# Attention with row sums taken over four key tiles in place of two, at four places of a group

### What does this kernel compute?

```python
qkv = x @ w_qkv.T + b_qkv
...
q = apply_rope(q, 0)
k = apply_rope(k, 0)
k = jnp.repeat(k, GROUP, axis=1)          # GROUP = 4
v = jnp.repeat(v, GROUP, axis=1)
scores = jnp.einsum('bhqd,bhkd->bhqk', q, k) / math.sqrt(HEAD_DIM)
scores = jnp.where(causal[None, None, :, :], scores, jnp.float32(-1e+20))
attn = jax.nn.softmax(scores, axis=-1)
out = jnp.einsum('bhqk,bhkd->bhqd', attn, v)
...
return out @ w_o.T + b_o
```

### What does the change do?

At the steps (2, 3), (3, 3), (3, 7) and (3, 11) GpSimd adds the pair before into the pair just made, again in two operations of two heads each, and TensorE sums this one buffer in one block. The block comes at the end of step x + 4, one step later than that of a pair, and the block of the pair before is left out, with VectorE's addition of it.

```diff
--- before.py
+++ after.py
@@ -358,6 +358,7 @@
 LEAD = 20
 LAG = 2
 SUM_LAG = 4
+FOURS = ((2, 3), (3, 3), (3, 7), (3, 11))
 
 
 MAXIMA = [(j, t, g) for c in range(CPB) for t in range(c * TPC, (c + 1) * TPC) for j in range(GRP) for g in range(c + 1)]
@@ -444,6 +445,20 @@
     return range(FIRST[x], FIRST[x + 1]) if x < TOTAL else range(0)
 
 
+def closes_four(x):
+
+    return 0 <= x < TOTAL and STEPS[x % NSTEP] in FOURS
+
+
+def sums_due(x):
+
+
+    pair, four = x - SUM_LAG + 1, x - SUM_LAG
+    if pair % 2 == 1 and 0 < pair < TOTAL and not closes_four(pair) and not closes_four(pair + 2):
+        return [pair]
+    return [four] if closes_four(four) else []
+
+
 def turns():
 
 
@@ -452,8 +467,8 @@
         for n in range(EARLY) if x < 0 else units_at(x):
             units.append(turn)
             turn += 1
-        if 0 < x - SUM_LAG + 1 < TOTAL and (x - SUM_LAG + 1) % 2 == 1:
-            pairs[x - SUM_LAG + 1] = turn
+        for y in sums_due(x):
+            pairs[y] = turn
             turn += 1
     return units, pairs
 
@@ -465,6 +480,8 @@
 
 
 UNIT_TURN, SUMS_TURN = turns()
+SUMS_IN_FRONT = dict(zip(list(SUMS_TURN)[1:], SUMS_TURN))
+FOUR_ENDS = [x for x in range(TOTAL) if closes_four(x)]
 
 
 def place(x):
@@ -533,6 +550,7 @@
         masked = sem("masked")
         pv_done = sem("pv_done")
         added = sem("added")
+        four_added = sem("four_added")
         o_copied = sem("o_copied")
         o_stored = [sem(f"o_stored{i}") for i in range(2)]
         l_stored = [sem(f"l_stored{i}") for i in range(2)]
@@ -704,7 +722,9 @@
                 pool.wait_ge(exp_done, GRP * (x + 1))
                 if kt * P >= c * CH:
                     pool.wait_ge(masked, diagonals_to(x))
-                if x >= 5:
+                if closes_four(x - 2):
+                    pool.wait_ge(four_added, 2 * (FOUR_ENDS.index(x - 2) + 1))
+                elif x >= 5:
                     pool.wait_ge(m_ready, SUMS_TURN[x - 4] + 1)
                 if first < off:
                     pool.tensor_copy(pairs[:, x // 2 % 2, :, first:off], probs[:, (x - 1) % RING, :, first:off])
@@ -713,12 +733,22 @@
                     pool.tensor_tensor(pairs[:, x // 2 % 2, heads, off:CH], probs[:, (x - 1) % RING, heads, off:CH],
                                        probs[:, x % RING, heads, off:CH], ALU.add).then_inc(added, 1)
 
+            def add_four(x):
+
+                pool.wait_ge(added, 2 * (x // 2 + 1))
+                for i in range(2):
+                    heads = slice(2 * i, 2 * i + 2)
+                    pool.tensor_tensor(pairs[:, x // 2 % 2, heads, :], pairs[:, x // 2 % 2, heads, :],
+                                       pairs[:, (x // 2 - 1) % 2, heads, :], ALU.add).then_inc(four_added, 1)
+
             for x in range(TOTAL):
                 _, c, kt, _ = place(x)
                 if kt * P >= c * CH:
                     mask(x)
                 if x % 2 == 1:
                     add_pair(x)
+                if closes_four(x):
+                    add_four(x)
 
         @block.vector
         def _(dve):
@@ -765,12 +795,13 @@
                 n, turn = p * CPB + c, SUMS_TURN[x]
                 total = l_sb[:, n % 2, off:CH]
                 dve.wait_ge(m_ready, turn + 1)
-                if kt == 1:
+                in_front = SUMS_IN_FRONT.get(x, -1)
+                if in_front // NSTEP != p or place(in_front)[1] != c:
                     if n >= 2:
                         dve.wait_ge(l_stored[n % 2], n // 2 * DMA)
                     dve.tensor_copy(total, ps_m[:, turn % MB, off:CH]).then_inc(m_used, 1)
                 else:
-                    dve.wait_ge(m_used, SUMS_TURN[x - 2] + 1 + MB)
+                    dve.wait_ge(m_used, SUMS_TURN[in_front] + 1 + MB)
                     dve.tensor_tensor(total, ps_m[:, turn % MB, off:CH], total, ALU.add).then_inc(m_used, 1)
 
             def maxima(ns):
@@ -786,8 +817,8 @@
 
             for x in range(TOTAL + SUM_LAG):
                 maxima(units_at(x))
-                if x - SUM_LAG + 1 in SUMS_TURN:
-                    sums_of(x - SUM_LAG + 1)
+                for y in sums_due(x):
+                    sums_of(y)
                 if x == TOTAL - LEAD + 4:
                     dve.wait_ge(sums_in, DMA)
                     invert(dve, sums[:, :], parts, inverted)
@@ -842,7 +873,10 @@
             def pair_sums(x):
                 off, turn = place(x - 1)[3], SUMS_TURN[x]
                 pe.wait_ge(m_used, turn + 1)
-                pe.wait_ge(added, 2 * (x // 2 + 1))
+                if closes_four(x):
+                    pe.wait_ge(four_added, 2 * (FOUR_ENDS.index(x) + 1))
+                else:
+                    pe.wait_ge(added, 2 * (x // 2 + 1))
                 for j in range(GRP):
                     ins = pe.matmul(ps_m[j * HD:(j + 1) * HD, turn % MB, off:CH], ones[:, :], pairs[:, x // 2 % 2, j, off:CH],
                                     start=True, stop=True, skip_group_check=True)
@@ -863,8 +897,8 @@
                     done = upto
                 if 0 <= x - LAG < TOTAL:
                     values(x - LAG)
-                if x - SUM_LAG + 1 in SUMS_TURN:
-                    pair_sums(x - SUM_LAG + 1)
+                for y in sums_due(x):
+                    pair_sums(y)
```

### Where does the old version spend its time?

The page is one execution under the profiler, slowest core; times in us unless marked ns, Lnnn a source line. Parts: engine busy times, 40 slices in busy tenths (PEclk is TensorE's granted clock), DMA queues, the critical chain, the costliest instruction groups (busy, mean ns, idle before and its releaser), DMA issues. The chain is left out here.

```text
span 3371.1 us, 51150 instructions
## 1 busy us (share of the span) xinstructions
PE 3226.2 (96%) x18554; PEld 1941.7 (58%) x18554; DVE 2319.1 (69%) x4766; ACT 1601.8 (48%) x3017; POOL 2085.2 (62%) x1455
## 2 busy tenths in 40 slices
PE   8999997999999999999999999999998899995996
PEld 7888885555555555555555555555553688862442
DVE  4323223988888888888888888888885466653885
ACT  3111110565566565566566566566566121214873
POOL 2444443577776776776776776776777255642775
PEclk9999997999999999999999999999999899997998
DMA  5443444010110110120110210210202433414231
GB/s 176 147 126 122 125 119 127 27 52 27 52 52 27 52 52 27 52 52 27 54 50 27 57 47 27 61 44 25 61 21 70 154 123 133 154 50 150 101 125 75
DMA packets 158635, 256.65 MB, mean 76 GB/s; under 512 B 46672, under 2 KB 55120, under 8 KB 156592
## 3 DMA queue, kind: packets, MB, share of 16 engines
q1 hardware_dynamic: 147888, 219.81, 21.2%
q0 software_dynamic: 10496, 33.57, 2.6%
HBM read 153.71 MB, written 98.57 MB: 75 GB/s over the span
## 5 line engine op out<-in xcount | busy, mean ns | idle before, releaser
L663 ACT ACTIVATE probs<-ps_s 128x512 f32<-128x512 f32 (+3 forms) x2560 | 1196.6, 542 | 841.6 <-PE ps_s L827 678.1
L713 POOL TENSOR_TENSOR pairs<-probs 128x1024 f32<-128x1024 f32 (+2 forms) x640 | 1231.6, 1945 | 436.2 <-ACT probs L663 388.1
L741 DVE TENSOR_REDUCE part_max<-ps_m 128x1 f32<-128x512 f32 x1536 | 1000.0, 684 | 81.8 <-PE ps_m L817 81.7
L827 PE MATMUL ps_s<-q_st,k_st 98*128 98x512 f32 (+3 forms) x2560 | 988.2, 399 | 10.7 <-ACT probs L663 6.8
L817 PE MATMUL ps_m<-k_st,q_st 96*128 96x512 f32 (+3 forms) x2560 | 905.7, 377 | 23.9 <-DMA q_st<-qk_halves 20.6
L827 PEld LDWEIGHTS ps_s<-q_st,k_st 98*128 98x128 f32 x2560 | 484.0, 190 | 559.2 <-ACT probs L663 258.4
L838 PE MATMUL ps_o<-probs,v_st 128*32 128x512 f32 (+3 forms) x5120 | 602.4, 542 | 1.9 <-POOL probs L697 1.9
L737 DVE CUSTOM_DVE_ANT_0 ps_m<-ps_m,causal 128x128 f32<-128x128 f32 (+3 forms) x1024 | 496.0, 498 | 126.2 <-PE ps_m L817 123.5
L817 PEld LDWEIGHTS ps_m<-k_st,q_st 96*128 96x128 f32 x2560 | 490.3, 193 | 111.9 <-issue 20.8
L847 PE MATMUL ps_m<-pairs,ones 128*32 128x512 f32 (+1 forms) x2560 | 306.5, 551 | 1.0 <-POOL pairs L713 1.0
L291 DVE SCALAR_TENSOR_TENSOR prod<-ps_qk,bqk,trig 128x512 f32<-128x512 f32 x160 | 109.0, 743 | 264.5 <-PE ps_qk L323 144.4
(11 more groups left out here) (96 smaller groups left out, 3469.9 us busy)
## 6 DMA issues: line engine op xcount, KB each, us to landing
qk_halves<-halves SPq DMA_DIRECT2D x160, 256.0 KB
q_st<-qk_halves SPq DMA_DIRECT2D x64, 512.0 KB, 4.7
q_st<-qk_halves SPq DMA_DIRECT2D x64, 256.0 KB, 3.4
att_o<-o_sb SPq DMA_DIRECT2D x64, 256.0 KB, 2.4
z<-x_chunks SPq DMA_DIRECT2D x8, 2048.0 KB, 13.5
x<-x SPq DMA_DIRECT2D x32, 512.0 KB, 7.1
x_in<-x_chunks SPq DMA_DIRECT2D x7, 2048.0 KB, 11.8
att<-att_o SPq DMA_DIRECT2D x7, 2048.0 KB, 8.6
```

The costliest lines, as they stand in the source:

```text
L663: act.activation(probs[:, x % RING, j, off:CH], ps_s[:, n % SB, off:CH], ACT.Exp, scale=HD ** -0.5).then_inc(exp_done, 1)
L713: pool.tensor_tensor(pairs[:, x // 2 % 2, heads, off:CH], probs[:, (x - 1) % RING, heads, off:CH], probs[:, x % RING, heads, off:CH], ALU. ...
L741: dve.tensor_reduce(part_max[:, j, t, g:g + 1], ps_m[:, bank, 0:w], AX.X, ALU.max).then_inc(m_used, 1)
L827: pe.matmul(ps_s[:, n % SB, off:CH], k_st[0:ROWS + 2, p % 2, kt * P:(kt + 1) * P], q_st[0:ROWS + 2, c, j, off:CH], start=True, stop=True). ...
```

### What were the times without the change?

| | |
|---|---|
| median of three runs | 3381.06 us |
| profiled execution | 3372.86 us |
| its span | 3371.1 us |
| TensorE (PE) busy | 3226.2 us, 96% |
| VectorE (DVE) busy | 2319.1 us, 69% |
| GpSimd (POOL) busy | 2085.2 us, 62% |
| ScalarE (ACT) busy | 1601.8 us, 48% |
| L847, sum blocks | 2560 records, 306.5 us busy |
| L713, adding pairs | 640 records, 1231.6 us busy |
| L774, adding row sums | 256 records, 159.9 us busy |
| granted TensorE clock, mean | 0.977 |

### Did it help?

Slower: a run takes 2.1% more time than it did.

The changed kernel takes 3450.43 us (median of four runs, 3449.29 to 3456.68), the kernel before 3382.18 us beside it: a ratio of 1.0208, 95% interval 1.0194 to 1.0222, or 68 us slower. The profiled execution after took 3449.29 us, its span is 3447.6 us.

The account below looks back on a forecast made before the run. TensorE was taken to set the pace in attention. From 3381 us, +7 us over 15 groups (+0.4 us each) and +6.5 us in the last group gave about 3394 us, range 3368 to 3412.

Parts of the forecast that it names:

- TensorE sets the pace, and a sum block costs about 0.9 to 1.0 us: Attention: TensorE's blocks stand end to end; 64 sum blocks taken out, about 61 us of TensorE if every one counted.
- At chunk 2 there is room for the addition: Query chunk 2: four GpSimd operations end at 1550.7, the next mask came at 1550.53 before; 0.97 us gained per group.
- At chunk 3 eight operations end 37.8 us after the first, and TensorE stands idle for 4.3 us: Chunk 3, first diagonal mask: five pairs and three fours on GpSimd; three saved blocks lost and 1.4 us more.
- After it GpSimd keeps up again, shifted by the same 1.4 us, so a group loses 0.4 us in all: Usual group, behind the mask of chunk 3: gains 0.97, loses 1.4 us; +7 us over 15 groups.
- In the last group the backlog costs 7.5 us: Last group, no group follows to hide GpSimd's backlog: +7.5 us on the chain closing attention, less 0.97 from chunk 2.
- The strongest way to a faster kernel: the additions of pair to pair are shorter: Mask some 3 us sooner, a group gains about 2.5 us, 3341 us; chance of faster by over 0.2%: 0.18.
- The rival that each large addition of GpSimd costs its share: Set up for the follow-ups, no chance given: three places keep three quarters of the loss, 3433 us; one place, 3399 us.

### Why was the prediction too low?

The time measured is 3450.43 us, 68 us slower than before; forecast was 3394 us, 12 us slower. The direction was right, the size was not, and the time lies outside the range of 3368 to 3412 us.

**The main cause.** GpSimd, loaded with three more additions of 4.7 us in chunk 3, comes to the mask of the tile (3, 12) late. TensorE, which had no idle time to speak of, stands still for about 4.3 us in each group. After that it runs for 6.8 us at half its clock (granted clock 0.51, 1.2 GHz), where the same blocks had taken 3.7 us. With 17 matmuls whose results are thrown away put in front of the late block, so that TensorE kept busy while it waited, the granted clock stayed at 1.00, the blocks took 3.70 us, and the kernel took 3406.89 us in place of 3450.43. With the last of the four places alone taken back, the mask came in time and the kernel took 3352.84 us, faster than before.

The sum of a group, in microseconds: four sum blocks saved, -3.50 (measured with the additions of GpSimd shrunk to 8 columns: 122.27 us per group against 125.77); idle time, +4.26; half clock, 6.82 - 3.69 = +3.13. Together +3.89; the traces have +3.96. Over 15 groups +3.96 is 59 us. The last group is 16.2 us longer in the two traces, together 75.6 us of the 76.5 us between their spans. The medians are only 68 us apart, as the profiled execution of before was 9 us under the 3382.18 us of the four runs.

Point by point:

- *TensorE sets the pace, and a sum block costs about 0.9 to 1.0 us.* Right, at the low end: 0.87 us per block with three places, 0.88 us with the additions shrunk.
- *At chunk 2 there is room for the addition.* Right: chunk 2, from its first pair to that of chunk 3, went from 38.92 to 37.72 us, a gain of 1.2 us where 0.97 was forecast.
- *At chunk 3 eight operations end 37.8 us after the first, and TensorE stands idle for 4.3 us.* Right: 38.1 us to the mask, and an idle time of 4.26 us.
- *After it GpSimd keeps up again, shifted by the same 1.4 us, so a group loses 0.4 us in all.* This is the step that failed. It took the blocks behind the idle time at the durations of a trace in which TensorE never stood still there. They ran at half speed: 3.13 us a group more, some 47 us in 15 groups, which is most of the 56 us missed. The half clock was a term put at nothing: the idle time was priced by its own length alone. Without it a group lost 0.8 us, near the forecast of 0.4. In the run with the thrown-away matmuls the cost vanished while the wait for the mask, from the pair of (3, 3) to the values block, stayed at 38.9 us.
- *In the last group the backlog costs 7.5 us.* Near, for what the change itself adds: with pairs alone in that group it took 57.1 us, with the additions of pair to pair 65.3, so they cost 8.2 us. But before it was 49.1 us in the trace, and the other 8.0 us are there without any new addition in the group. They come with VectorE's inversion of the row sums and its split of W_o falling on GpSimd's additions: a subtraction took 2.75 us there and 0.69 us in a gap of GpSimd, ScalarE then waited 7.5 to 9.8 us for a load of W_o, and TensorE 7.3 to 10.4 us for the exponentials behind it. The traces of the change and of all five kernels built from it have this meeting, those faster than before too. The one trace of before has not, as TensorE's granted clock was 0.58 there for 3.5 us, which held GpSimd's next pair back by 1.5 us. No run took the meeting away by itself, and whether the usual execution of before has it stays open. If it has, the 8.0 us are no cost of the change, and 59.4 + 8.2 = 67.6 us (an estimate from these traces) is what the medians show, 68 us.
- *The strongest way to a faster kernel: the additions of pair to pair are shorter.* They are not, 4.7 us as all others.

The Trainium skill, in "TensorE: Matmul & The Clock Gate", section "HAM oscillation — how this bites in real kernels", tells of a matmul kernel that waits for a transfer after each short burst and then does the next burst at half rate, again and again. The trace here agrees, with GpSimd in the place of the transfer: 6.82 us at 0.51 once per group. The Trainium skill's "GPSIMD Engine Reference", section "1. Specifications", says that GpSimd shares its SBUF interfaces with VectorE, and that VectorE's operations with two SBUF inputs contend for them. By that the subtraction would be stretched as it is, from 0.69 to 2.75 us; the runs here show the times and not the interface.

The rival that each large addition of GpSimd costs its share is refuted from both sides: three additions in a group gave a kernel 29 us faster than before, and the single addition ahead of the mask one 65 us slower (3447.26 us). It is the place that counts.

### What carries over to other kernels?

Where a busy TensorE would have to wait, price the wait twice: by its length, and by the blocks after it at the slow clock, here 3.1 us behind a wait of 4.3. When work moves to an engine with gaps, add up its queue to the next result that TensorE waits for, not its busy share over the stage: GpSimd was 69% busy over the span and yet 4.3 us late at one point, and leaving out the one addition just ahead of that point turned 68 us of loss into 29 us of gain. If a wait can't be avoided, work that is thrown away but keeps TensorE busy can be worth having; here it gave back 43.5 of the 68 us.

### What did the runs show of the hardware that was not expected?

- An idle time of 2.56 us is enough to halve TensorE's clock, but not each time. Behind the same wait one group went on at 1.94 us for a values block, the next at 1.06 us, and the group without a slowed stretch was 3.3 us shorter (127.52 against 130.86 us). Nine of 13 groups were of the long kind and four of the short.
- The clock can fall with no wait of that length ahead. In the trace of before, in the last group, the granted clock was 0.58 from 2572.00 to 2575.50, and the longest single wait in the 12 us ahead of it was 0.48 us; at the same place of the changed kernel it stayed at 1.00, with TensorE busy for 10.37 of the 12 us ahead in both traces.
- VectorE's operations between tiles in SBUF are stretched beside GpSimd's additions, a subtraction of 128x512 from 0.69 to 2.75 us and a split of 128x1024 from 1.22 to 3.35 us, while GpSimd's own addition grows from 4.7 to 5.3 or 5.7 us, once to 6.66 us in the trace of before.
